# A four-layer graph network: every 96th tile of edges, instead of every 64th, is fetched row by row

### Which function is being tuned?

```python
# layer 0 (attention), 1 (softmax), 2 (relations), 3 (convolution)
m   = avg_a * relu(relu(relu(hs @ W1 + b1) @ W2 + b2) @ W3 + b3)     # hs = h[src]
h_neigh = segment_sum(m, dst) / max(deg, 1)
...
agg = segment_sum(h[src] * weights[:, None], dst)
...
agg = segment_sum(h[src] * norm, etype * n_nodes + dst)
node_repr = einsum('rnd,rdf->nf', agg, W_rel) + h_bias + h @ loop_weight
...
out = segment_sum(xw[src] * norm[:, None], dst) + b
# after each layer: x = layernorm(x + layer(x))
```

### What was edited?

`SPAN` becomes 24: the tiles fetched by row are the last of every 96, 16 in a pass instead of 25, and SyncE issues 5 or 6 row copies in a group instead of 8. As 96 is no power of two, the setup finds the number of the period by a multiplication and a shift in place of a shift alone. The node indices of all helped tiles are read with one DMA at the start of the pass, in place of one DMA per helped tile two periods ahead.

```diff
--- before.py
+++ after.py
@@ -63,12 +63,11 @@
 FAR = 64.0
 RELS, BASES = 32, 8
 TROW = 136
-SPAN = 16
-BY_GROUP = P // SPAN
-PERIOD = SPAN * GRP
-HELPED = TILES // PERIOD
+SPAN = 24
+HELPED = TILES // (SPAN * GRP)
 SLOTS = RING + 2
-assert PERIOD & (PERIOD - 1) == 0 and RING <= PERIOD
+DIVIDE = 2 ** 16 // (SPAN * GRP) + 1
+assert all(t * DIVIDE >> 16 == t // (SPAN * GRP) for t in range(TILES + 1)) and RING <= SPAN * GRP
 
 
 def bcast_mid(ap, n):
@@ -693,10 +692,12 @@
             v.tensor_copy(win_t[:], ps_win).then_inc(rows_ok, 1)
             v.tensor_copy(block_t[:], ps_block).then_inc(rows_ok, 1)
             then(v.tensor_copy(tile_t, ps_tile))
-            then(v.tensor_scalar(turn_i, tile_t, PERIOD.bit_length() - 1, 1, op0=ALU.arith_shift_right,
-                                 op1=ALU.bitwise_and))
-            then(v.tensor_scalar(last_i, tile_t, PERIOD - 1, None, op0=ALU.bitwise_and))
-            then(v.tensor_scalar(last_i, last_i, float(PERIOD - 1), None, op0=ALU.is_equal))
+            then(v.tensor_scalar(turn_i, tile_t, float(DIVIDE), None, op0=ALU.mult))
+            then(v.tensor_scalar(turn_i, turn_i, 16, None, op0=ALU.arith_shift_right))
+            then(v.scalar_tensor_tensor(out=last_i, in0=turn_i, scalar=-float(SPAN * GRP), in1=tile_t,
+                                        op0=ALU.mult, op1=ALU.add))
+            then(v.tensor_scalar(last_i, last_i, float(SPAN * GRP - 1), None, op0=ALU.is_equal))
+            then(v.tensor_scalar(turn_i, turn_i, 1, None, op0=ALU.bitwise_and))
             then(v.scalar_tensor_tensor(out=last_i, in0=turn_i, scalar=1.0, in1=last_i,
                                         op0=ALU.add, op1=ALU.mult))
             then(v.tensor_scalar(slot_i, tile_t, RING - 1, None, op0=ALU.bitwise_and))
@@ -883,7 +884,7 @@
 def by_row(t):
 
 
-    return t % PERIOD == PERIOD - 1
+    return t % (SPAN * GRP) == SPAN * GRP - 1
 
 
 def gathered_count(layer, g):
@@ -914,38 +915,29 @@
 
 
     def __init__(self, sb, sem, name, table, rows):
-        self.src = sb(f"{name}_row_src", [1, 4, P], I32)
-        self.listed = [sem(f"{name}_row_listed{k}") for k in range(2)]
+        self.src = sb(f"{name}_row_src", [1, HELPED, P], I32)
+        self.listed = sem(f"{name}_row_listed")
         self.landed = [sem(f"{name}_row_landed{k}") for k in range(2)]
         self.name, self.table, self.rows = name, table, rows
 
-    def list_rows(self, sp, w, k):
-
-        if k < HELPED:
-            at = P * (PERIOD * k + PERIOD - 1)
-            sp.dma_start(self.src[:, k % 4, :], w["src"][at:at + P].rearrange("(a e) -> a e", a=1)
-                         ).then_inc(self.listed[k % 2], 16)
-
-    def begin(self, sp, w):
-
-        self.list_rows(sp, w, 0)
-        self.list_rows(sp, w, 1)
-        self.regs = [sp.alloc_register(f"{self.name}_row{r}") for r in range(2 * BY_GROUP)]
-
-    def fetch(self, sp, g, w):
+    def list_rows(self, sp, w):
+
+        of = w["src"][0:HELPED * SPAN * GRP * P].rearrange("(k t e) -> k t e", t=SPAN * GRP, e=P)
+        sp.dma_start(self.src[:], of[:, SPAN * GRP - 1:SPAN * GRP, :].rearrange("k t e -> t k e")
+                     ).then_inc(self.listed, 16)
+        self.regs = [sp.alloc_register(f"{self.name}_row{r}") for r in range(-(-P // SPAN))]
+        sp.wait_ge(self.listed, 16)
+
+    def fetch(self, sp, g):
 
         k, part = g // SPAN, g % SPAN
         if k >= HELPED:
             return
-        first = BY_GROUP * part
-        if part == 0:
-            sp.wait_ge(self.listed[k % 2], 16 * (k // 2 + 1))
-            self.list_rows(sp, w, k + 2)
-        if part % 2 == 0:
-            sp.load(self.regs, self.src[0:1, k % 4, first:first + 2 * BY_GROUP])
-        for r in range(BY_GROUP):
-            node = sp.snap(self.regs[BY_GROUP * (part % 2) + r], min_val=0, max_val=N - 1)
-            sp.dma_start(self.rows[first + r:first + r + 1, RING + k % 2, :],
+        first, end = P * part // SPAN, P * (part + 1) // SPAN
+        sp.load(self.regs[0:end - first], self.src[0:1, k, first:end])
+        for r in range(first, end):
+            node = sp.snap(self.regs[r - first], min_val=0, max_val=N - 1)
+            sp.dma_start(self.rows[r:r + 1, RING + k % 2, :],
                          self.table[bass.ds(node, 1), :]).then_inc(self.landed[k % 2], 16)
 
     def wait(self, sp, g):
@@ -958,7 +950,7 @@
 def pace_gathers(sp, sh, layer, used, slot_free, rows_ready, helper, w):
 
 
-    helper.begin(sp, w)
+    helper.list_rows(sp, w)
     regs = [sp.alloc_register(f"free{layer}_{k}") for k in range(8)]
     for g in range(GATHERS + 1):
         at = g + LEAD - RING_GROUPS
@@ -969,7 +961,7 @@
             sp.wait_ge(used, done)
             sp.sem_inc(slot_free, 1)
         if g < GATHERS:
-            helper.fetch(sp, g, w)
+            helper.fetch(sp, g)
         if g > 0:
             sp.wait_ge(sh.gathered[(g - 1) % RING_GROUPS], gathered_count(layer, g - 1))
             helper.wait(sp, g - 1)
```

### What does the profiler show before the change?

The page is one execution under the profiler, slowest core; times in us unless marked ns, Lnnn a source line. Parts: engine busy times, 40 slices in busy tenths (PEclk is TensorE's granted clock), DMA queues, the critical chain, the costliest instruction groups (busy, mean ns, idle before and its releaser), DMA issues. The chain is left out here.

```text
span 8887.1 us, 210619 instructions
## 1 busy us (share of the span) xinstructions
PE 5039.5 (57%) x27621; PEld 4088.1 (46%) x27622; DVE 4686.8 (53%) x17831; ACT 1898.2 (21%) x9775; POOL 6169.1 (69%) x6430
## 2 busy tenths in 40 slices
PE   4666666666756666666626666666664444444443
PEld 3555555555644444444426565666653222222222
DVE  5555555555455555555565555555554444444445
ACT  1222222222122222222234444444431000000000
POOL 2777777777177777777727777777765777777772
PEclk7555555555755555555558888878886555555555
DMA  3222222222122222222232222222222111111112
GB/s 123 64 64 64 64 64 64 65 64 63 52 65 65 65 65 65 65 65 65 63 78 68 69 69 69 69 69 69 69 72 65 54 54 54 54 54 54 54 54 75
DMA packets 441864, 578.52 MB, mean 65 GB/s; under 512 B 139603, under 2 KB 331129, under 8 KB 440701
## 3 DMA queue, kind: packets, MB, share of 16 engines
q0 software_dynamic: 204992, 437.00, 18.6%
q10 hardware_dynamic: 135531, 79.84, 3.0%
q1 hardware_dynamic: 100886, 57.80, 2.5%
HBM read 541.08 MB, written 33.08 MB: 65 GB/s over the span
## 5 line engine op out<-in xcount | busy, mean ns | idle before, releaser
L906 POOL DMA_INDIRECT rows<-table_rows,src_all x3174 | 3010.0, 948 | 979.6 <-issue 967.4
L906 POOL DMA_INDIRECT rows<-table,src_all x1587 | 1539.2, 970 | 569.5 <-issue 483.7
L906 POOL DMA_INDIRECT rows<-x,src_all x1587 | 1545.7, 974 | 483.8 <-issue 483.8
L989 DVE TENSOR_TENSOR acc<-acc,out 128x129 f32 (+2 forms) x6012 | 1688.8, 281 | 169.5 <-PE out L2324 0.8
L2324 PE MATMUL out<-rows,S 128*32 x4008 | 918.7, 408 | 1081.2 <-SPq L976 1020.1
L2324 PEld LDWEIGHTS out<-rows,S 128*32 128x32 f32 x4008 | 562.0, 156 | 1437.7 <-issue 1314.3
L2030 PE MATMUL per_base<-S,still 128*128 128x128 f32 x4016 | 671.8, 320 | 736.3 <-issue 467.0
L1146 PE MATMUL out<-rows,S 128*128 x4008 | 1016.7, 433 | 113.5 <-DVE S L1176 67.5
L1624 PE MATMUL out<-rows,S 128*64 x4008 | 984.6, 426 | 163.1 <-DVE S L1667 105.1
L2030 PEld LDWEIGHTS per_base<-S,still 128*128 128x128 f32 x4016 | 589.7, 225 | 803.6 <-issue 638.2
L1146 PEld LDWEIGHTS out<-rows,S 128*128 128x128 f32 x4008 | 875.9, 322 | 157.4 <-issue 155.6
(11 more groups left out here) (318 smaller groups left out, 5683.7 us busy)
## 6 DMA issues: line engine op xcount, KB each, us to landing
rows<-table SPq DMA_DIRECT2D x3200, 0.5 KB
rows<-table_rows SPq DMA_DIRECT2D x3200, 0.5 KB
rows<-x SPq DMA_DIRECT2D x3200, 0.5 KB
rows<-table_rows SPq DMA_DIRECT2D x3200, 0.5 KB
rows<-table_rows,src_all POOLq DMA_INDIRECT x3174
types<-types_tiled ACTq DMA_DIRECT2D x506, 64.0 KB
l_rel_rows<-rel_tiled ACTq DMA_DIRECT2D x1010, 32.0 KB
rows<-table,src_all POOLq DMA_INDIRECT x1587
```

The source lines that it names most:

```text
L906: pool.indirect_dma_start(out=rows[:, t % RING, :], out_offset=None, in_=table[:, :], in_offset=bass.IndirectOffsetOnAxis(ap=sh.src_all[:, ...
L989: ins = v.tensor_tensor(to, to, out[0:rows, m % 2, u, 0:width], ALU.add)
```

### How long did it take before?

| | |
|---|---|
| time, median of 3 | 8905.4 us (8888.99 to 8909.37) |
| the profiled execution | 8888.99 us, span 8887.1 us |
| GpSimd busy | 6169.1 us (69%), 6430 instructions |
| TensorE matmul busy | 5039.5 us (57%) |
| VectorE busy | 4686.8 us (53%) |
| ScalarE busy | 1898.2 us (21%) |
| granted TensorE clock, mean | 0.605 |
| DMA queue of the gathers | 204992 packets, 437.00 MB, 18.6% of 16 engines |

### What happened to the run time?

Run time went up by 0.55%.

The time went from 8905.0 to 8950.7 us (medians; 8947.07 to 8952.98 after), a ratio of 1.0055 with a 95% interval of 1.0043 to 1.0067: 0.55% slower. The kernel before was timed a fourth time for this, so its median is 8905.0 and no longer 8905.4 us. Ten further timings of after lie between 8943.4 and 8960.4 us. The profiled execution of after took 8924.39 us (span 8922.5), 35.4 us more than the profiled one of before; both profiled executions lie under the medians.

A forecast was written before the change was run, and what follows sets the result against it. GpSimd's back-to-back issue of gathers was taken to bound each edge pass: 8905.4 us plus 45.5 us for 36 more gathers gives 8951 us, less 1 us for fewer packets, so 8950 us, range 8932 to 8962.

The forecast's parts named there:

- this one term: In the four edge passes, GpSimd issues 36 more gathers at 1.265 us each, adding 45.5 us to the end.
- GpSimd's issue of gathers sets the length of each pass: In each edge pass GpSimd gathers back to back, never waiting for a buffer; all idle times are 0.3 us at most.
- Each gather costs 0.960 us busy and 0.305 us of pause, 1.265 us: On GpSimd in the edge passes, one gather takes 0.960 us busy plus 0.305 us between, together 1.265 us.
- The saved row copies are worth about 1 us: On SyncE, 4,608 fewer row copies lie beside the path; fewer packets beside the gathers take 1 us off.
- The new listing and the setup steps cost nothing visible: Listing costs SyncE about what four waits of 15.5 us did, beside GpSimd's gathers; two VectorE setup steps, under 1 us.
- The rival, that the row copies lengthen the gathers and that fewer copies give the time back: Row copies cause gathers' 127 us over clean ones; a third fewer returns 42 us: 8909 us; chances 0.07 same, 0.03 faster.
- slack on SyncE: In the passes SyncE already waits 475.8 + 268.0 + 245.7 us for landed rows, so removing its copies shortens nothing.

### Why was the prediction right?

The kernel became slower by 45.7 us because GpSimd issues 36 gathers more, and GpSimd's issue is what the kernel waits for. The prediction said so and forecast 8950 us by this one term, less 1 us; 8950.7 us was measured. That the two agree within 1 us is luck: the interval of the ratio leaves 38 to 60 us for the change. The steps stand as follows.

- **GpSimd's issue of gathers sets the length of each pass: right.** Nothing stops GpSimd: its longest pause between two gathers of a pass is 0.3 us before and after the change. In both traces the last addition of the last pass starts 9.8 us after the last gather does. The four passes are 37.4 us longer in the trace after the change, and what lies outside them is 2.0 us shorter. The cause of the slower time is the 36 gathers (nine in each of four passes) that the change hands back from SyncE to GpSimd. With 36 gathers left out of the changed kernel, and everything else of the change kept, the time was 0.9997 (0.9988 to 1.0007) of that before the change; with 52 gathers more than that in the new code, and 2,048 row copies fewer, it was 59.5 us longer.

- **Each gather costs 0.960 us busy and 0.305 us of pause, 1.265 us: right in size, though not known as closely as the forecast looks.** The measured difference is 45.7 us by the medians, 1.27 us for each of 36 gathers; the interval of the ratio, 38 to 60 us, allows 1.1 to 1.7. Where one constant of the old code was changed so that 52 gathers were added, the time rose by 59.9 us (44 to 73), 1.15 us for each, and the two traces of before and after have 37.4 / 36 = 1.04 us for each. Whether one more gather costs the mean or somewhat less is open: 1.04 to 1.27 us is what was seen. The Trainium skill, page "DMA: Bandwidth & Descriptors", section "SWDGE vs HWDGE vs iDMA", says that GpSimd's cores compute the descriptors of its DMAs in software. The trace agrees in that a gather of 128 rows occupies GpSimd itself, for a median of 0.944 us before and after the change.

- **The saved row copies are worth about 1 us: right that they are beside the path.** With 11,776 of the 12,800 copies left out of the old kernel the time fell by 7.7 us by the medians, by 15 us at most (ratio 0.9992, 0.9983 to 1.0002). The change removes 4,608 copies, in proportion 3 us, 6 us at most. The 1 us of the prediction was a guess, and no run resolves it. The Trainium skill, page "DMA: Bandwidth & Descriptors", section "Rules for kernel authors", says of spreading DMAs over SyncE, ScalarE and GpSimd that it only saves issue time. The traces agree: the issue time saved on SyncE came out as longer waits of SyncE, 2183.7 us instead of 989.5, and the issue time added on GpSimd as a longer kernel.

- **The new listing and the setup steps cost nothing visible: right.** With every 128th tile fetched by row, the old code took 8940.4 us and the new code 8937.4 us on the same chip. In the traces before and after the change the first gather starts at 193.4 and 193.6 us.

- **The rival, that the row copies lengthen the gathers and that fewer copies give the time back: refuted, and its price was too high by far.** It took all that the means of 948, 970 and 974 ns have over 940 ns, 127 us, as the copies' doing, and a third of it as the gain. (The change removes 36% of the copies, so by its own terms the gain was 46 us and not 42.) Two kernels with the same number of gathers, one with 8,192 row copies and one with 1,024, had means of 949, 959 and 976 ns and of 949, 958 and 975 ns, and times 5.0 us apart, on one chip. What is left for the copies is the first pass: 970 ns in the trace before the change, 962 after it, 19 us between 970 and the 958 ns with the fewest copies. The kernel with twice the copies had 964 ns there, so the 970 ns do not simply follow the number of copies; up to 15 us for nearly all copies together is what the measured times leave open. What lengthens the gathers of the third pass to some 975 ns, in every trace, is open. The Trainium skill, page "SBUF — State Buffer", section "SBUF: two separate sides", has a warning that GpSimd can't write its descriptors while VectorE runs an operation in a 2-port perf mode; no run here tests whether that is the 975 ns.

- **What the prediction passed over.** It spoke of slack on SyncE without saying how many more copies would use it up. With the helped tiles doubled and 100 gathers fewer, the kernel took 14152 us: a group took 8.2 us instead of 5.0 in its first pass, as SyncE's 16 copies in a group outlast GpSimd's four gathers, and GpSimd waited 5737.8 us for slots. So the old share of 8 copies in a group lay on the side where each gather counts, and the change moved away from the balance, not through it.

### What carries over to other kernels?

When one engine issues back to back and its waits show nothing but its own pause, price a change by how many instructions that engine gains or loses, times the duration plus the pause of one; here 36 x 1.265 us gave 45.5 us, and 45.7 us was measured. Work that a second engine takes over is free while that engine still waits, and its waits for the first one are the measure of what it can take (here 989.5 us, where twice the helped tiles asked for some 6,300 us more); past that point the first engine's waits name the second, and each further instruction costs in full. A longer mean than the shortest duration is not proof of contention with the neighbour: take the neighbour's work away and see if the mean moves.

### What did the runs show of the hardware that was not expected?

Loading five or six registers at once can cost SyncE more than loading sixteen, and it is not the number of registers that decides. The instruction that reads the node indices into registers, as the trace has it (times; shortest/median/longest ns), in the kernel before (16 registers), after (5 or 6), in the old code with every 128th tile (8) and the new code with every 128th tile (4):

```profile
L945 SPq TENSOR_LOAD <-l_row_src x800: 971/1140/1394, 195.2 to 8705.1; - x160
```

```profile
L937 SPq TENSOR_LOAD <-l_row_src x1536: 527/1235/1463, 195.7 to 8666.3; - x192
```

```profile
L945 SPq TENSOR_LOAD <-l_row_src x768: 524/689/870, 193.2 to 8677.8; - x192
```

```profile
L937 SPq TENSOR_LOAD <-l_row_src x1536: 300/465/719, 196.0 to 8680.7; - x192
```

The range after the change, 527 to 1463 ns, holds three kinds of loads that follow one another in turn. Their first indices stand at 0, 5, 10, 16, 21, 26 and so on among the 128 of a tile. Three loads in a row of the second pass, whose first indices are 80, 85 and 90:

```profile
L937 SPq TENSOR_LOAD <-l_row_src x1: 701/701/701, 2632.5 to 2632.5; - x1
L937 SPq TENSOR_LOAD <-l_row_src x1: 1236/1236/1236, 2637.4 to 2637.4; - x1
L937 SPq TENSOR_LOAD <-l_row_src x1: 1432/1432/1432, 2642.5 to 2642.5; - x1
```

The first two load five registers each, the third six. Over the whole trace, 512 loads of five whose first index is a multiple of 16 have a median of 694 ns (527 to 748), and 512 loads of five from other places one of 1235 ns (1079 to 1353). So the number of registers, which is the same in both, is not the reason. The place of the first index is what the code makes different; that it is the cause was not tried by itself. The loads of 16, 8 and 4 registers in the other kernels all start at a multiple of their number.

The durations of these loads add up to 889.1 us before the change and to 1694.5 us after it. In the kernel before with 11,776 copies left out they add up to 70.5 us, 818.6 us less, and SyncE's waits for rows were 5935.8 us longer. So a copy takes SyncE (5935.8 - 818.6) / 11776 = 0.43 us, as an estimate. The 4,608 copies that the change saves are then about 2,000 us, its dearer loads take 805 us of that, and about 1,200 us should be left; the waits grew by 1194.2 us. The dearer loads cost nothing here, since SyncE is not waited for.

The same estimate accounts for the kernel with twice the helped tiles. Its 12,800 additional copies are some 5,560 us, and its loads (of 32 registers, 1613.5 us in all) take 724 us more. Of SyncE's waits for rows 962 us are used up, from 989.5 to 27.8. That leaves about 5,300 us by which SyncE makes the kernel longer; 5,274 us was measured. One more helped tile is 128 copies and eight loads of 16 registers, some 64 us of SyncE, so its 989.5 us of waits before the change have room for about 15 more in the whole kernel, which would save some 19 us of GpSimd. This is an estimate; no run tried it.
